# Last sequence reordered, with identity matmuls in three of TensorE's waits ahead of the experts

**Profiler page.** One profiled execution on the slowest core, in us unless ns is written; L12 is line 12 of the kernel. 1 busy time (PEld: TensorE's weight loads), 2 busy tenths in 40 slices (PEclk: granted clock), 3 DMA queues, 4 the chain that ended last, 5 costly groups with the idle time before them and its releaser, 6 DMA issues.

```text
span 770.6 us, 11322 instructions
## 1 busy us (share of the span) xinstructions
PE 618.2 (80%) x3217; PEld 413.6 (54%) x3217; DVE 523.6 (68%) x1588; ACT 292.5 (38%) x704; POOL 266.0 (35%) x278
## 2 busy tenths in 40 slices
PE   3758798989988989998889899897865189767860
PEld 2326466657655655764566576565653176444530
DVE  1635748886897888689788868977687936434510
ACT  3344444454553345455334545423201025333420
POOL 3132433342523334143233425233212053456632
PEclk9988998899998989999998999998896669989975
DMA  9000200102102010210201020044052139865422
GB/s 297 12 1 1 62 1 1 36 1 90 35 0 91 0 34 0 89 34 0 89 0 34 0 89 7 0 127 116 1 173 69 62 86 269 225 178 109 71 28 28
DMA packets 37360, 49.09 MB, mean 64 GB/s; under 512 B 4064, under 2 KB 32448, under 8 KB 37184
## 3 DMA queue, kind: packets, MB, share of 16 engines
q1 hardware_dynamic: 32320, 40.17, 16.9%
q0 software_dynamic: 4992, 8.39, 6.2%
HBM read 34.63 MB, written 12.88 MB: 62 GB/s over the span
## 4 chain that ended last, share of the span: by engine, by line
DVE 34%; PE 31%; issue 14%; DMA 12%; ACT 5%; POOL 1%; DVEq 1%; POOLq 0%; ACTq 0%; SPq 0%
DMA out_y<-cth,sidxi 11%; PE bR L595 9%; DVE acc L1312 6%; PE bR L610 4%; PE bY L551 2%; DVE acc L1315 2%; DVE dtv L1291 2%; PE bY L552 2%; PE bSEG L505 2%; DVE first L1520 2%; DVE keys L1523 1%; DVE sc L1413 1%; DVE xr L1261 1%; PE bCS L538 1%; PE bY L554 1%
## 5 line engine op out<-in xcount | busy, mean ns | idle before, releaser
L595 PE MATMUL bR<-front 128*128 128x512 f32 x288 | 155.6, 678 | 27.8 <-DVE acc L1315 26.0
L595 PEld LDWEIGHTS bR<-front 128*128 128x128 f32 x288 | 56.5, 211 | 88.7 <-issue 50.5
L1125 POOL TENSOR_TENSOR xc<-cth,acc 128x512 f32<-128x512 f32 x40 | 51.0, 1275 | 143.7 <-ACT cth L851 143.1
L1312 DVE SCALAR_TENSOR_TENSOR acc<-bR,cw,acc 128x511 f32<-128x511 f32 x80 | 59.8, 747 | 22.7 <-ACT acc L844 19.7
L1132 POOL TENSOR_TENSOR sq<-sq 128x256 f32<-128x256 f32 x32 | 23.3, 727 | 122.2 <-ACT sq L918 122.2
L610 PE MATMUL bR<-wout,g 128*128 128x256 f32 x256 | 63.2, 409 | 2.6 <-DVE ms L1380 2.6
L1221 POOL DMA_INDIRECT out_y<-cth,sidxi x24 | 38.3, 1596 | 63.5 <-ACT cth L1038 29.0
L610 PEld LDWEIGHTS bR<-wout,g 128*128 128x128 f32 x256 | 52.3, 207 | 11.6 <-DVE ms L1380 3.4
L551 PE MATMUL bY<-xc,dskip_diag 128*128 128x128 f32 x256 | 54.4, 296 | 0.9 <-ACT csT L894 0.9
L552 PE MATMUL bY<-Wt,xd 128*128 128x128 f32 x256 | 51.4, 284 | 0.0
L1116 POOL TENSOR_TENSOR Wt<-Ex,cbm 128x512 f32<-128x512 f32 x32 | 42.3, 1321 | 19.8 <-issue 17.2
(11 more groups left out here) (232 smaller groups left out, 1341.5 us busy)
## 6 DMA issues: line engine op xcount, KB each, us to landing
rows<-xr SPq DMA_DIRECT2D x8, 640.0 KB, 3.3
front<-in_x SPq DMA_DIRECT2D x8, 512.0 KB, 3.7
xres<-in_x SPq DMA_DIRECT2D x8, 512.0 KB, 6.0
out_y<-yo SPq DMA_DIRECT2D x8, 512.0 KB, 4.9
wgu<-in_w_gate SPq DMA_DIRECT2D x12, 192.0 KB, 4.2
wgu<-in_w_up SPq DMA_DIRECT2D x12, 192.0 KB, 4.4
wdr<-in_w_down SPq DMA_DIRECT2D x12, 192.0 KB, 5.4
front<-in_w_gate SPq DMA_DIRECT2D x10, 192.0 KB, 4.4
```

The costliest lines, as they stand in the source:

```text
L595: last = mm(dst[:], win[:, k, m * P:(m + 1) * P], xnT[:, k, :], start=(k == 0), stop=(k == KD - 1))
L1125: tt(xc[:, par, c], cth[:, n % 2], acc[:, n % 2], ALU.mult).then_inc(xc_ready, 1)
L1312: stt(a[:, k:L], src[:, 0:L - k], cw[:, c, 3 - k:4 - k], a[:, k:L], ALU.mult, ALU.add).then_inc(conv_step, 1)
```

**Starting point.**

- median time of 3 executions: 768.55 us (768.3 to 769.61)
- time of the profiled execution: 772.37 us
- its span: 770.6 us
- busy: TensorE, VectorE, ScalarE, GpSimd: 80%, 68%, 38%, 35% of the span
- mean granted clock of TensorE: 0.898 of full speed
- from 560 to 570 us: TensorE busy, VectorE busy, granted clock: 6.65 us, 8.24 us, 0.83
- from 570 to 590 us: 10.26 us, 15.81 us, 0.74
- from 590 to 620 us: 10.68 us, 24.62 us, 0.67
- from 620 to 700 us: 66.28 us, 36.38 us, 0.87

**Reference program.**

```python
def mixer(x):                       # x: (8, 512, 256)
    z, xBC, dt = split(x @ W_in.T)
    x_ssm, B, C = split(silu(causal_conv4(xBC)))
    y = ssd(x_ssm, softplus(dt + dt_bias), -exp(A_log), B, C) + x_ssm * D
    y = y * rsqrt(mean(y * y) + EPS)
    return y * silu(z) @ W_out.T

def ffn(x):
    scores = sigmoid(x @ gate_w)                 # (4096, 64)
    keep the 4 best of 8 groups (by the sum of the 2 best scores + bias in a group)
    ids = top 6 of scores + bias in these groups; w = 2.5 * scores[ids] / sum
    each expert takes the first 48 of its tokens, in token order
    routed = sum of w * (silu(t @ w_gate[e]) * (t @ w_up[e])) @ w_down[e]
    shared = silu(x @ ws_gate) * (x @ ws_up) @ ws_down
    return routed + shared

x = x + mixer(layernorm(x))
x = x + ffn(layernorm(x))
```

**Modification.** It makes six alterations around the last sequence (iterations 7 and 8 of the pipeline):

- On VectorE the merge of the three pairs of sequences (`merge_six`, 288 wide) is apart from that of the seventh (`merge_seven`, 560 wide), where both were one merge 800 wide. Setting up the lists and four rounds of `merge_six` stand between the last tiles of iteration 7.
- The choice of experts of the seventh sequence is held back from iteration 7 and stands ahead of the last sequence's residual.
- TensorE computes the last sequence's output projection tile by tile into `bXT` and `bSEG`, each as its input is ready, and the sums of squares into `bSM`, in `last_out`.
- The shared expert of the last sequence (its activation, its down projection and the sum into `yo`) stands behind the index lists, at the start of the experts.
- TensorE runs 18, 20 and 30 matmuls of the identity with itself, 128x128, into the bank `bCS`, which nobody reads there: behind the transposes of the seventh sequence's choices, behind the shared expert's up projection, and behind the transposes of the last sequence's choices.
- SyncE loads the last residual and the weights of five experts from iteration 7 on.

```diff
@@ -230,7 +230,8 @@
         PAIRS = NSEQ // 2 - 1
         base = part(PAIRS, "sz")
         gk = part(PAIRS * CAP, "sz").rearrange("p (u q) -> p u q", q=CAP)
-        cat = part(2 * (2 * PAIRS * CAP + L), "sz", E).rearrange("p (n q) -> p n q", n=2)
+        cat = part(2 * (2 * PAIRS * CAP), "sz", E).rearrange("p (n q) -> p n q", n=2)
+        six = ktok[0:E]
 
         gate_up_w, down_w = [wgu[:, n] for n in range(KEPT)], [wdr[:, n] for n in range(KEPT)]
         for home in ["front"] * FRONT_HOMES + ["xc"] * XC_HOMES + ["sz"]:
@@ -301,6 +302,7 @@
         g_ready, sq_ready, sqh_step, ss_ready = S_("g_ready"), S_("sq_ready"), S_("sqh_step"), S_("ss_ready")
         c_step, x1_ready, x2_ready, lex_ready = S_("c_step"), S_("x1_ready"), S_("x2_ready"), S_("lex_ready")
         selt_ready = S_("selt_ready")
+        early_ready = S_("early_ready")
         sel_ready, rw_ready = S_("sel_ready"), S_("rw_ready")
         gth_ready, hs_ready, yo_ready = S_("gth_ready"), S_("hs_ready"), S_("yo_ready")
         take_step = S_("take_step")
@@ -445,7 +447,7 @@
 
             def iteration(it, par, hasA, hasB, hasC, before, more):
 
-                if hasC:
+                if hasC and not (isinstance(it, int) and it == NSEQ):
                     load_residual(it - 1)
                 if hasA:
                     move_c(it + 1, 1 - par)
@@ -454,11 +456,12 @@
                 if isinstance(it, int) and it == NSEQ - 1:
                     for i in range(KEPT, KEPT + FRONT_HOMES):
                         expert_weights(i)
-                if isinstance(it, int) and it == NSEQ:
+                    load_residual(NSEQ - 1)
+                if hasC:
+                    store_c(it - 1)
+                if isinstance(it, int) and it == NSEQ - 1:
                     for i in range(KEPT + FRONT_HOMES, WRING):
                         expert_weights(i)
-                if hasC:
-                    store_c(it - 1)
 
             iteration(-1, 1, True, False, False, None, False)
             iteration(0, 0, True, True, False, None, True)
@@ -596,6 +599,12 @@
                                   start=(k == 0), stop=(k == KD - 1))
                 last.then_inc(projA_ready, 1)
 
+            def out_tile(dst, par, j):
+                for h in range(H):
+                    last = mm(dst[:, j % 2 * D:(j % 2 + 1) * D], g[:, par, h, j * P:(j + 1) * P],
+                              wout[:, h], start=(h == 0), stop=(h == H - 1))
+                return last
+
             def finish(s, par, name):
                 dst = bR[BANK[name]]
                 if name == "ssq":
@@ -605,10 +614,7 @@
                 elif name in ("out0", "out1"):
                     pe.wait_ge(g_ready, at(s, TILES, TILES - 1))
                     for half in range(2):
-                        j = 2 * int(name[3]) + half
-                        for h in range(H):
-                            last = mm(dst[:, half * D:(half + 1) * D], g[:, par, h, j * P:(j + 1) * P],
-                                      wout[:, h], start=(h == 0), stop=(h == H - 1))
+                        last = out_tile(dst, par, 2 * int(name[3]) + half)
                 elif name == "router":
                     pe.wait_ge(trC_copied, 1 + at(s, KD, KD - 1))
                     for j in range(TILES):
@@ -627,13 +633,36 @@
                                   start=True, stop=True)
                 last.then_inc(projC_ready, 1)
 
-            def turn_choices(s):
+            def turn_choices(s, dst):
 
                 pe.wait_ge(sel_ready, 1 + at(s, 1))
                 apart(pe)
                 for j in range(TILES):
-                    last = tr(bR[BANK["sel"]][0:E, j * P:(j + 1) * P], sel[:, j], ident[:])
+                    last = tr(dst[0:E, j * P:(j + 1) * P], sel[:, j], ident[:])
                 last.then_inc(selt_ready, 1)
+
+            def keep_clock(n):
+
+                for _ in range(n):
+                    mm(bCS[:, 0:P], ident[:], ident[:], start=True, stop=True)
+
+            def last_out(par):
+
+                s = NSEQ - 1
+                pe.wait_ge(xd_ready, at(s, TILES, TILES - 1))
+                pe.wait_ge(g_ready, at(s, TILES, 1))
+                out_tile(bXT, par, 0)
+                out_tile(bXT, par, 1).then_inc(early_ready, 1)
+                pe.wait_ge(ex_ready, at(s, TILES, TILES - 1))
+                pe.wait_ge(g_ready, at(s, TILES, 2))
+                out_tile(bSEG, par, 2)
+                pe.wait_ge(ss_ready, at(s, TILES, TILES - 1))
+                pe.wait_ge(cb_ready, at(s, TILES, TILES - 1))
+                for j in range(TILES):
+                    last = mm(bSM[:, j:j + 1], ss[:, par, j * P:(j + 1) * P], ones[:, 0:1], start=True, stop=True)
+                last.then_inc(projC_ready, 1)
+                pe.wait_ge(g_ready, at(s, TILES, 3))
+                out_tile(bSEG, par, 3).then_inc(projC_ready, 2)
 
             pe.wait_ge(consts_ready, 1)
 
@@ -670,11 +699,22 @@
                         elif name == "sel":
                             if hasC:
                                 slot_wait(pe, name, it - 2, hasA, hasC, prior)
-                                turn_choices(it - 2)
+                                turn_choices(it - 2, bR[BANK["sel"]])
                         elif hasC:
                             slot_wait(pe, name, it - 1, hasA, hasC, prior)
                             finish(it - 1, 1 - par, name)
 
+                if isinstance(it, int) and it == NSEQ:
+                    last_out(1 - par)
+                    fill("sel")
+                    keep_clock(18)
+                    fill("LN2a", "LN2b")
+                    wait_read(pe, "sel", NSEQ - 2)
+                    fill("router", "gate", "up")
+                    keep_clock(20)
+                    turn_choices(NSEQ - 1, bTR)
+                    keep_clock(30)
+                    return
                 if hasB:
                     front(it, par, 0)
                 fill("ssq", "sel", "out0", "out1", "LN1a")
@@ -710,7 +750,6 @@
             schedule(pe, iteration)
 
 
-            turn_choices(NSEQ - 1)
             pe.wait_ge(ktok_ready, 1)
             tr(bTR[0:CAP, 0:E], ktok[E:P], ident[E:P, E:P]).then_inc(tokt_ready, 1)
             pe.wait_ge(idx_ready, 1)
@@ -755,7 +794,9 @@
             def turn_hidden(i):
 
                 pe.wait_ge(ehs_ready, i + 1)
-                if i >= 2:
+                if i < 2:
+                    pe.wait_ge(yo_ready, 1 + at(NSEQ - 1, 2, 1))
+                else:
                     pe.wait_ge(ht_copied, i - 1)
                 tr(bR[i % 2][0:F, 0:P], ehs[:, i % 2], ident[:]).then_inc(ht_ready, 1)
 
@@ -783,6 +824,9 @@
                 last.then_inc(out_ready, 1)
 
             token_rows(0)
+            for name in ("down0", "down1"):
+                slot_wait(pe, name, NSEQ - 1, False, True, (False, True))
+                finish(NSEQ - 1, 1, name)
             token_rows(1)
             turn_tokens(0)
             for i in range(ET + 2):
@@ -1377,7 +1421,8 @@
             def mean_square(s):
 
                 c_ready(s, "ssq")
-                ts(ms[:], bR[BANK["ssq"]][:, 0:TILES], 4.0 / DI, 4.0 * RMS_EPS, ALU.mult, ALU.add
+                src = bSM if isinstance(s, int) and s == NSEQ - 1 else bR[BANK["ssq"]]
+                ts(ms[:], src[:, 0:TILES], 4.0 / DI, 4.0 * RMS_EPS, ALU.mult, ALU.add
                    ).then_inc(ssq_read, 1)
 
             def residual(s, half):
@@ -1386,10 +1431,18 @@
                     dve.wait_ge(xres_loaded, 16 * (s + 1))
                     if some(s) or s > 0:
                         dve.wait_ge(yo_ready, 1 + at(s - 1, 2, 1))
-                c_ready(s, f"out{half}")
+                if isinstance(s, int) and s == NSEQ - 1:
+                    src = [bXT, bSEG][half]
+                    if half == 0:
+                        dve.wait_ge(early_ready, 1)
+                    else:
+                        c_ready(s, "out1")
+                else:
+                    src = bR[BANK[f"out{half}"]]
+                    c_ready(s, f"out{half}")
                 for q in range(2):
                     j = 2 * half + q
-                    last = stt(x1[:, j], bR[BANK[f"out{half}"]][:, q * D:(q + 1) * D], rms[:, j:j + 1],
+                    last = stt(x1[:, j], src[:, q * D:(q + 1) * D], rms[:, j:j + 1],
                                xres[:, j], ALU.mult, ALU.add)
                 last.then_inc(x1_ready, 1)
 
@@ -1500,10 +1553,10 @@
                                    ALU.mult, ALU.add)
                     last.then_inc(yo_ready, 1)
 
-            def choose(s, par):
+            def choose(s, par, src):
 
                 dve.wait_ge(selt_ready, 1 + at(s, 1))
-                tt(keys[par * E:(par + 1) * E, 0, CAP:], bR[BANK["sel"]][0:E, :], rank_rev[0:E, :], ALU.mult
+                tt(keys[par * E:(par + 1) * E, 0, CAP:], src[0:E, :], rank_rev[0:E, :], ALU.mult
                    ).then_inc(keys_ready, 1)
 
             def take(k, rounds):
@@ -1555,16 +1608,23 @@
```

(81 more changed lines are left out.)

**After the run.** The edit saved 0.71% of the run time.

| | before | after |
|---|---|---|
| median time | 769.04 us (763.43 to 771.46, 20 executions) | 762.64 us (759.1 to 768.61, 20 executions) |
| ratio | | 0.9929, 95% interval 0.991 to 0.9947 |
| time of the profiled execution | 772.37 us | 760.08 us |
| its span | 770.6 us | 758.0 us |
| mean granted clock of TensorE | 0.898 | 0.913 |

The kernel became 6.4 us faster by the medians; the ratio puts the gain at 5.5 us, between 4.1 and 6.9. A median of 762.0 had been predicted. What repeats from one execution to the next within about a tenth of a microsecond is the path between fixed points up to the index lists, and it is told in such stretches; the stretch behind the lists varies more, as the last three runs show.

What follows compares the result with a forecast made beforehand. The path through VectorE's merging, the last residual, norm and routing, and TensorE's bursts to the index lists sets the scatter chain's end; gains of 6.7, 0.7 and 0.8 less 2.0 give 6.2 us: 762.0 us, range 757.0 to 766.0.

Steps and rivals of the forecast that it cites:

- The last sequence's normalised rows 6.7 us earlier: Last tile to normalised rows: output projection starts about 5 us earlier, merge rounds shrink and move; rows at 576.8, not 583.5.
- The merging among the last tiles costs at most 0.5 us: Among the last tiles: the work put there fits VectorE's waits within 0.5 us.
- The router's wait, 0.7 us gained: Router's 7.9 us wait: four and a half merge rounds, 7.2 us, fill it, hiding TensorE's faster clock; 0.7 us gained.
- From routing to the last scan, 0.8 us gained: From 591.4 to 606.6 us: 2.8 us shared expert and 1 us scan leave, 3.2 us merging enters; about 0.8 gained.
- The down projection between the token rows, 2.0 us lost: Experts' start: the last shared down projection, 1.97 us, lies between token rows where TensorE is dense; 2.0 us lost.
- An early rise: Experts' start: TensorE's clock was expected to stay low; if it rose instead, 4 us more would go.
- The sum: Whole path to the first scatter: the gains less the loss at the experts' start give 6.2 us gained.
- the first term: Up to the last sequence's normalised rows: 6.7 us gained.
- the other two gains: Router's wait, 0.7 us gained, and the stretch from 591.4 to 606.6 us, about 0.8 us gained.
- the loss behind the list: Experts' start: 2.0 us lost to the last shared down projection between the token rows.
- The way from the list to the end: Behind the index lists: a chain of scatters, each waiting for the one before, moves one for one with the lists.
- The side that didn't happen: Identity matmuls at low clock, about 0.45 us each, overrun norm by 3 us, list by 1.5; 4 more exposed: 771 us.

Runs made afterwards that it cites:

- the last three runs: Kernel before unaltered, twice, and kernel before with 68 identity matmuls in its three waits; from cast of `idxT` to first scatter 23.30, 20.81 and 20.96 us.
- a second comparison: Changed kernel, unaltered, timed again beside the kernel before: 762.03 us against 767.7, ratio 0.991 (0.9876 to 0.9944).

**Why the prediction was right, and which steps were not.**

The prediction said 762.0 us, faster, in the range 757 to 766; the kernel took 762.64 us, against 769.04 before.

**The main cause.** The path from the last sequence's last tile to the merged index list became 8.5 us shorter (56.76 to 48.25 us), and 8.1 of these come from the reordering. Everything behind the list starts from it: the experts, and the chain of their scatters, 122.0 to 123.4 us in the kernel before and 119.6 and 121.3 in the changed one. So an earlier list ends the kernel earlier. With the 68 identity matmuls taken out of the changed kernel it took 763.96 us against 769.09 (ratio 0.9927, as with them), and 48.62 us of path. With only the identity matmuls put into the old kernel it took 769.05 against 769.09, and its path to the list stayed at 56.71 us. Three parts of the reordering were put back, each alone, in the changed kernel. With the list merging moved back from between the tiles the kernel took 766.69 us (769.09 before) and the path 52.30; with the output projection moved back behind the seventh sequence's choices 766.07 us (767.7 before, a difference within the noise) and 52.98; with the shared expert moved back ahead of the list 766.31 us (769.09 before) and 50.97. The first two meet at the residual, which waits for the later of TensorE and VectorE: of the 7.65 us gained up to the normalised rows, 4.0 stay without the merging's move and 2.8 without the projection's, so together they give a little more than the two apart. The seventh sequence's held-back choice and the earlier loads were not run apart.

**The last sequence's normalised rows 6.7 us earlier, since the projection starts about 5 us earlier and less merging stands beside the residual.** Right in mechanism, a little small: 7.65 us, counted from the last tile (22.04 to 14.39 us). The projection started 5.3 us earlier, counted the same way. TensorE was busy from 560 to 568 us without a break at a granted clock of 1.00, where the projection in the kernel before lay in a stretch of 0.86 (567 to 576 us) and took 8.46 us; it now takes 8.0 with 0.95 us of sums of squares inside it. And the residual's second half, which a merge round had held back 2.2 us behind the projection, now follows it within 0.3.

**The merging among the last tiles costs at most 0.5 us.** Right: the two tiles in question took 23.06 and 22.98 us, against 22.75 to 22.78 in the kernel before.

**The router's wait, 0.7 us gained, since VectorE's merging of 7.2 us fills it and TensorE's rate no longer shows.** This step was wrong in its reason. (Four and a half rounds at the prices given, 1.55 us each, are 7.0 us and not 7.2; they took 7.06.) The wait went from 7.93 to 7.56 us, and VectorE idled 0.57 us at its end: TensorE and ScalarE still set it. The 18 identity matmuls kept the rate only up to the first of two groups of transposes (0.75 us against 1.12). The second group took 1.13 us and the router 3.65 us, exactly as before. Without the identity matmuls the wait was 7.94 us.

**From routing to the last scan, 0.8 us gained.** It was 0.5 us (16.06 to 15.57); the terms named, 2.8 and 1 us out and 3.2 in, give 0.6. The shared expert's 2.8 us on VectorE did leave: put back there, they made this stretch 2.7 us longer.

**The down projection between the token rows, 2.0 us lost.** The size was wrong, and which way depends on the execution compared. The down projection took 3.48 us and not 1.97, as TensorE was at half its clock there (0.50 from 608 to 615 us). The clock stayed low at the experts' start, as foreseen, and TensorE idled 7.65 us ahead of the list's transpose, where about 7 was said. That this idle is the reason isn't shown: with only the identity matmuls put into the old kernel the idle was 4.38 us, and the clock in the first 7 us behind the list was 0.54 all the same. From the list to the first scatter the changed kernel took 23.65 and 23.46 us. The kernel before took 23.29, 23.30 and 20.81 us in three executions, because the clock rises early in one and late in the others: 7 to 14 us behind the list it was 1.00 in the early one and 0.58 in the late ones. Against the late ones the loss is 0.3 us, against the early one 2.7. An early rise is thus worth 2.5 us in the kernel before, less than the 4 us that the prediction put on one.

**The sum.** The terms came to 6.2 us. The path to the first scatter is 8.2 us shorter (80.05 to 71.90) where the old kernel's clock rose late, and 5.8 us (77.58 to 71.82, the mean of two) where it rose early. The measured gain is 5.5 us by the ratio (4.1 to 6.9), and 6.9 (4.3 to 9.5) in a second comparison. That lies near the smaller of the two paths, while the profiled executions, their chains of scatters included, would give more: the kernel before took 772.37, 772.72 and 768.66 us in its three, two of them over 3 us above its median. How often each rise comes wasn't measured, so a microsecond or two of the sum stays open. The total was close in part by luck: the first term was too small by 1 us, the other two gains too large by 0.6 together, and the loss behind the list is 0.3 or 2.7 us where 2.0 was set.

**The way from the list to the end.** It was taken as a chain of scatters, each waiting for the one before, that moves one for one with the list. It did move with the list, but the chain is not of scatters alone: in the kernel before 9 of the 24 waited last for the landing of the one before, in the changed kernel 6, and the others for the experts' work, which starts from the list too.

**The side that didn't happen.** Identity matmuls at the low rate overrunning their waits, the strongest way to a slower kernel: 18 took 4.18 us, 20 took 4.63 and 30 took 6.86, all at the full rate, 0.23 us each and not 0.45. Each group followed TensorE's own work at once, and each ended 0.8 us or more ahead of the data that TensorE waited for.

**What to carry to other kernels.**

Look at the tail behind a pipelined loop as a path of its own: what only the tail's end needs (here a merge of six sequences' lists, known long before) belongs into the engine's waits inside the loop, and what nobody waits for (the shared expert) belongs behind the point that releases the long chain. Such work may even grow by the move: here the merging took VectorE 17.2 us in place of 14.7, but only 11.2 of them behind the last tile. When two engines meet at one instruction, move both forward, and test each alone afterwards. Dummy matmuls brought 0.4 us here, in the one wait that TensorE's bursts ended last, and nothing in the time that shows; before adding them, find out which waits end with a TensorE burst at the low clock, and how soon it follows them.

**What the runs showed of the hardware.**

- A kernel's stretch can have two lengths through the clock alone. From the list to the first scatter the same program took 23.3 us twice and 20.8 once, with the way to the list equal to 0.1 us in all three, and a granted clock of 0.58 or 1.00 in the second 7 us. One profile each of before and after gave 0.4 us lost in this stretch; with the third profile of the kernel before it would have been 2.8.
- In the kernel before, the granted clock from 618 to 625 us was 0.50, half of the full rate (1.2 of 2.4 GHz), while TensorE was busy 6.45 of 7 us, after an idle of 10.64 us. These are the windows from 618 to 641 us of that execution (columns: window, us, busy of PE, PEld, DVE, ACT and POOL, clock, DMA share, GB/s):

```profile
618.00:625.00 7.00, 6.45 (x29) 6.36 (x30) 1.46 (x7) 0.60 (x1) 4.55 (x5) 0.50 0.29 78
625.00:632.00 7.00, 6.38 (x34) 4.81 (x34) 2.65 (x17) 2.54 (x6) 4.72 (x6) 0.58 0.53 132
632.00:641.00 9.00, 8.87 (x71) 6.36 (x69) 4.63 (x25) 5.64 (x18) 1.44 (x2) 1.00 0.55 136
```

  The Trainium skill ("TensorE: Matmul & The Clock Gate", Part 1: The HAM clock gate) puts it so: "the default state is throttled, and activity releases the throttle." The windows agree: 0.50 behind the idle, 1.00 behind the busy stretch.
- Identity matmuls did not hold the clock here over work with gaps. After 4.18 us of them and 1.92 us of idle, TensorE's next four transposes took 0.75 us and the four after those, behind 0.69 us more of idle, 1.13.
- A scan's time goes with its width: a MAX8 took 0.99 us on 800 columns, 0.74 on 560 and 0.45 on 288. Splitting the merge into a narrow early part and a wider late one made it longer in all, 17.2 us of VectorE's timeline against 14.7, and shorter where it counts: 6.0 of the 17.2 lie between the last tiles.
